# Layer norm statistics, roots and scaling of the last stage shared differently among ScalarE, GpSimd and VectorE

## The edit

- ScalarE takes the statistics of blocks 0 to 7 (`act_statistics`): one pass for the mean, one for the squared deviation, each with an accumulated sum. Blocks 0 to 2 are taken ahead of the last batch's weights, 3 to 7 behind ScalarE's last one-hot.
- VectorE takes those of blocks 8 to 24: 8 to 16 within the last batch, 17 to 24 behind the last merge.
- Roots come in four pieces (blocks 0 to 5, 6 to 12, 13 to 17, 18 to 24): ScalarE takes a square root, VectorE its reciprocal, one Newton step and the shift. Each further `root` stands in ScalarE's program behind the scaling of the piece before. GpSimd's power is gone.
- ScalarE scales blocks 0 to 20, GpSimd 21, VectorE 22 to 24. Blocks 18 to 24 are scaled last (before: 15 to 24). The ScalarE queue issues the store of block 21.
- GpSimd starts on blocks 0 and 1 ahead of its last three arrivals. It divides and adds for blocks 0 to 22, VectorE for 23 and 24, as before.
- In the last batch `alpha` stands in PSUM, and one VectorE operation of `carries` moves behind two others.

```diff
@@ -58,12 +58,12 @@
 OP, OT, OE, OG = 125, 4, 500, 100
 
 PARTS = [(0, 5), (5, 5), (10, 5), (15, 3), (18, 3), (21, 2), (23, 2)]
-FINAL = 15
-OUTS = [(0, 5), (5, 5), (10, 5)]
-BY_ACT, BY_POOL, BY_DVE = (15, 4), (19, 2), (21, 4)
-CHAIN, LATE = 6, 8
-MAGIC = 0x5F3759DF
-NEWTON = 3
+FINAL = 18
+OUTS = [(0, 6), (6, 7), (13, 5)]
+ROOTS = OUTS + [(FINAL, WINDOWS - FINAL)]
+BY_ACT, BY_POOL, BY_DVE = (18, 3), (21, 1), (22, 3)
+ACT_STATS, SOON_STATS = 8, 3
+CHAIN, LATE, SOON = 6, 8, 2
 assert LANES * 2 == GROUPS and NB * B == STEPS and FULL == LANES - 1 and OP * OT == OE and OE * OG == E
...
@@ -249,6 +249,7 @@
         psAB = psC[0:H, 0:2 * B].rearrange("p (s k) -> p s k", k=2)
         psLR = psC[0:BH, 32:32 + 2 * B].rearrange("p (k s) -> p k s", k=2)
         psAl = psC[:, 64:64 + H]
+        alpha_of = lambda b: alpha[:, :] if b < NB - 1 else psC[:, 80:80 + H]
         pair = lambda q: psD[q % 2][:, 0:GE]
...
@@ -450,8 +450,6 @@
             store_out(BY_DVE[0], BY_DVE[1] - 1)
             for lo, hi in ((0, TAIL_SPRAY), (TAIL_SPRAY, TAIL)):
                 sp.dma_start(out[(WINDOWS - 1) * P + lo:(WINDOWS - 1) * P + hi, :], xres[lo:hi, WINDOWS - 1, :]).then_inc(o_st, 16)
-            sp.wait_ge(o_pool, BY_POOL[1])
-            store_out(*BY_POOL)
             sp.wait_ge(o_st, 16 * (len(OUTS) + 5))
...
@@ -511,6 +509,7 @@
             pool.nop(nofuse=True).then_inc(edges_ok, 1)
 
 
+            nc.gpsimd.memset(epsc[:, :], LN_EPS).then_inc(eps_set, 1)
             pool.wait_ge(rec_out, 16)
             pool.wait_ge(gcol_made, 1)
             pool.nop(nofuse=True)
...
@@ -541,13 +540,11 @@
                                                  bass.IndirectOffsetOnAxis(ap=idx[:, g, t:t + 1], axis=0)).then_inc(gath[g % FLIGHT], 16)
                 if g >= BEHIND:
                     arrived(g - BEHIND)
-            for g in range(GROUPS - BEHIND, GROUPS):
-                arrived(g)
-
-
-            def normalise(c):
+
+            def normalise(c, lo=0, hi=WINDOWS):
 
                 w0, n = PARTS[c]
+                w0, n = w0 + lo, min(n, hi) - lo
                 pool.wait_ge(rd_made, c + 1)
                 for w in range(w0, w0 + n):
                     a = accW[:, w, :, 0:D]
...
@@ -557,30 +554,16 @@
                     x_ = xres[:, w, :].rearrange("p (h d) -> p h d", h=H)
                     nc.gpsimd.tensor_tensor(x_, accW[:, w, :, 0:D], x_, ALU.add).then_inc(ysum_made, 1)
 
-            def roots(c):
-
-                w0, n = OUTS[c]
-                ws = slice(w0, w0 + n)
-                pool.wait_ge(mv_made, w0 + n)
-                nc.gpsimd.tensor_scalar(vare[:, ws], mv[:, ws, 1], 1.0, LN_EPS, ALU.mult, ALU.add).then_inc(var_made, 1)
-                nc.gpsimd.tensor_scalar(nmean[:, ws], mv[:, ws, 0], -1.0, 0.0, ALU.mult, ALU.add).then_inc(var_made, 1)
-                pool.wait_ge(var_made, 2 * c + 2)
-                nc.gpsimd.tensor_tensor(rstd[:, ws], vare[:, ws], neghalf[:, ws], ALU.pow).then_inc(pow_made, 1)
-                pool.wait_ge(pow_made, c + 1)
-                nc.gpsimd.tensor_tensor(shift[:, ws], nmean[:, ws], rstd[:, ws], ALU.mult).then_inc(dev_made, 1)
-
-            nc.gpsimd.memset(neghalf[:, :], -0.5).then_inc(neghalf_set, 1)
-            pool.wait_ge(neghalf_set, 1)
-            normalise(0)
+            normalise(0, 0, SOON)
+            for g in range(GROUPS - BEHIND, GROUPS):
+                arrived(g)
+            normalise(0, SOON, PARTS[0][1])
             normalise(1)
-            roots(0)
             normalise(2)
             normalise(3)
-            roots(1)
             normalise(4)
             normalise(5)
-            roots(2)
-            pool.wait_ge(shift_made, 1)
+            pool.wait_ge(shift_made, len(ROOTS))
             for w in range(BY_POOL[0], BY_POOL[0] + BY_POOL[1]):
                 nc.gpsimd.tensor_scalar(xres[:, w, :], xres[:, w, :], rstd[:, w:w + 1], shift[:, w:w + 1], ALU.mult, ALU.add).then_inc(o_pool, 1)
...
@@ -882,7 +865,7 @@
                 act.wait_ge(al_mm, b + 1)
                 if b >= 1:
                     act.wait_ge(acc_scaled, b)
-                nc.scalar.activation(alpha[:, :], psAl, ACT.Exp, scale=-1.0).then_inc(al_made, 1)
+                nc.scalar.activation(alpha_of(b), psAl, ACT.Exp, scale=-1.0).then_inc(al_made, 1)
 
             def weights(b):
                 act.wait_ge(dif_made, b + 1)
...
@@ -904,6 +887,28 @@
                     slot = nc.scalar.snap(s_regs[i], min_val=0, max_val=RING - 1)
                     c_ = nc.scalar.copy(ssx[:, :, i * H:(i + 1) * H], G[:, ds(slot, 1), :, ROW:TROW].rearrange("p a t c -> p (a t) c"))
                 c_.then_inc(ssx_made, 1)
+
+            def act_statistics(w0, w1):
+
+                act.wait_ge(ysum_made, w1)
+                act.wait_ge(z_mm, NB)
+                for w in range(w0, w1):
+                    if w:
+                        act.wait_ge(part_made, 2 * w)
+                    nc.scalar.activation(msd[:, 0, :], xres[:, w, :], ACT.Identity, scale=1.0 / (16 * F), accum_out=part[:, w:w + 1]).then_inc(part_made, 1)
+                    act.wait_ge(part_made, 2 * w + 1)
+                    nc.scalar.activation(msd[:, 1, :], xres[:, w, :], ACT.Square, bias=part[:, w:w + 1], scale=-1.0 / 16, accum_out=mv[:, w, 1:2]).then_inc(part_made, 1)
+                nc.scalar.activation(mv[:, w0:w1, 0], part[:, w0:w1], ACT.Identity, scale=16.0).then_inc(mean_made, 1)
+
+            def root(c):
+
+                w0, n = ROOTS[c]
+                act.wait_ge(eps_set, 1)
+                if w0 < ACT_STATS:
+                    act.wait_ge(part_made, 2 * min(w0 + n, ACT_STATS))
+                if w0 + n > ACT_STATS:
+                    act.wait_ge(mv_made, w0 + n - ACT_STATS)
+                nc.scalar.activation(dev[:, w0:w0 + n], mv[:, w0:w0 + n, 1], ACT.Sqrt, bias=epsc[:, 0:1]).then_inc(sqrt_made, 1)
 
             for s_, n in stored(WINDOWS):
                 act.wait_ge(s_, n)
...
@@ -926,6 +931,8 @@
                             scores_of(b, 6, B)
                         if i == 6:
                             keep_logits(b)
+                        if b == NB - 1 and i == 9:
+                            act_statistics(0, SOON_STATS)
                         if i == 9:
                             weights(b)
                     if b >= 1:
...
@@ -941,14 +948,20 @@
                 for w in range(w0, w0 + n):
                     nc.scalar.activation(xres[:, w, :], xres[:, w, :], ACT.Identity, bias=shift[:, w:w + 1], scale=rstd[:, w:w + 1]).then_inc(o_act, 1)
 
+            act_statistics(SOON_STATS, OUTS[0][1])
+            root(0)
+            act_statistics(OUTS[0][1], ACT_STATS)
             for c, (w0, n) in enumerate(OUTS):
-                act.wait_ge(dev_made, c + 1)
+                act.wait_ge(shift_made, c + 1)
                 finish(w0, n)
-            act.wait_ge(shift_made, 1)
+                root(c + 1)
+            act.wait_ge(shift_made, len(ROOTS))
             finish(*BY_ACT)
-            w0, n = BY_ACT
-            act.wait_ge(o_act, w0 + n)
-            act.dma_start(out[w0 * P:(w0 + n) * P, :].rearrange("(w p) f -> p w f", p=P), xres[:, w0:w0 + n, :]).then_inc(o_st, 16)
+            for w0, n in (BY_ACT, BY_POOL):
+                act.wait_ge(o_act, BY_ACT[0] + BY_ACT[1])
+                if (w0, n) == BY_POOL:
+                    act.wait_ge(o_pool, BY_POOL[1])
+                act.dma_start(out[w0 * P:(w0 + n) * P, :].rearrange("(w p) f -> p w f", p=P), xres[:, w0:w0 + n, :]).then_inc(o_st, 16)
 
 
         @block.vector
...
@@ -1276,12 +1289,12 @@
                     dve.wait_ge(open_kept, b)
                 v.tensor_tensor_scan(o[:, 0, 2:12], lcomb[:, bs], psAB[:, :, 1], o[:, 0, 1:2], ALU.mult, ALU.max).then_inc(open_made, 1)
                 v.tensor_tensor_scan(o[:, 1, 0:B][:, ::-1], rcomb[:, bs][:, ::-1], psAB[:, ::-1, 0], 0.0, ALU.mult, ALU.max).then_inc(open_made, 1)
+                dve.wait_ge(open_made, 2 * b + 2)
+                v.tensor_tensor(LR[:, :, :], o[:, :, 1:B + 1], links[:, :, bs], ALU.mult).then_inc(lr_made, 1)
+                v.tensor_tensor(rise[:, :], o[:, 1, 0:1], o[:, 0, 1:2], ALU.subtract).then_inc(rise_made, 1)
                 if b >= 1:
                     dve.wait_ge(al_mm, b)
                 v.tensor_scalar(ohB[:, :], iota_1[:, :], slotF[:, 1, b:b + 1], None, ALU.is_equal).then_inc(bump_made, 1)
-                dve.wait_ge(open_made, 2 * b + 2)
-                v.tensor_tensor(LR[:, :, :], o[:, :, 1:B + 1], links[:, :, bs], ALU.mult).then_inc(lr_made, 1)
-                v.tensor_tensor(rise[:, :], o[:, 1, 0:1], o[:, 0, 1:2], ALU.subtract).then_inc(rise_made, 1)
                 dve.wait_ge(rise_made, b + 1)
                 v.tensor_scalar(riseD[:, :], ident[0:H, 0:H], rise[:, 0:1], 0.0, ALU.mult, ALU.max).then_inc(bump_made, 1)
...
@@ -1335,7 +1348,7 @@
                 dve.wait_ge(merged, s)
                 if i == 0:
                     dve.wait_ge(al_made, b + 1)
```

(96 more changed lines are left out.)

## What the kernel has to compute

```python
h_all = jnp.einsum('nf,rof->rno', x, W).reshape(r, n, h, d)
h_src, h_dst = h_all[edge_type, src], h_all[edge_type, dst]
scores = einsum('ehd,hd->eh', h_src, attn_src) + einsum('ehd,hd->eh', h_dst, attn_dst)
scores = where(scores > 0, scores, 0.2 * scores)
amax = maximum(segment_max(scores, dst, n), 0.0)
w = exp(scores - amax[dst])
w = w / (segment_sum(w, dst, n) + 1e-12)[dst]
gnn = segment_sum(h_src * w[..., None], dst, n).reshape(n, h * d)
y = x + gnn
out = (y - mean(y)) / sqrt(var(y) + 1e-5)      # over the 256 features
```

## Where the time went without the edit

| what | value |
|---|---|
| time, median of 3 | 719.6 us (718.83 to 721.07) |
| time of the profiled execution | 720.32 us |
| its span | 718.5 us |
| busy over the span | PE 77%, DVE 71%, POOL 58%, ACT 49% |
| 680 to 690 us | DVE 8.76 us, POOL 9.66, ACT 7.04, PE 7.40, granted clock 0.64 |
| 690 to 700 us | DVE 9.29 us, POOL 9.68, ACT 2.57, PE 6.77, granted clock 1.00 |
| 700 to 710 us | DVE 9.11 us, POOL 5.01, ACT 3.27, PE 0 |
| 710 to 718.5 us | DVE 1.10 us, POOL 0.63, ACT 1.38, PE 0, DMA 47% |

### Profiler output for the unedited kernel

One profiled execution on the slowest core, in us unless ns is written; L12 is line 12 of the kernel. 1 busy time (PEld: TensorE's weight loads), 2 busy tenths in 40 slices (PEclk: granted clock), 3 DMA queues, 4 the chain that ended last, 5 costly groups with the idle time before them and its releaser, 6 DMA issues.

```text
span 718.5 us, 13003 instructions
## 1 busy us (share of the span) xinstructions
PE 555.8 (77%) x2807; PEld 399.6 (56%) x2807; DVE 513.6 (71%) x1450; ACT 351.6 (49%) x1177; POOL 414.2 (58%) x465
## 2 busy tenths in 40 slices
PE   7989999994577878777878777877877777778570
PEld 5978899993244555455555545554554545445340
DVE  5955323111568778978898987898789788788885
ACT  4543445545035455536555546454564554645432
POOL 0000100003777777777777777777777777777792
PEclk9999999997559999999999999999999999999886
DMA  7049879975657766767666666677766777664113
GB/s 238 1 197 351 285 273 302 340 289 160 185 148 191 195 169 173 198 182 197 177 177 195 191 192 178 169 192 187 195 176 172 187 191 195 187 162 116 24 51 128
DMA packets 76258, 134.96 MB, mean 188 GB/s; under 512 B 43752, under 2 KB 51085, under 8 KB 73010
## 3 DMA queue, kind: packets, MB, share of 16 engines
q1 hardware_dynamic: 55908, 77.14, 33.4%
q0 software_dynamic: 19168, 55.52, 30.1%
q10 hardware_dynamic: 1104, 1.47, 0.7%
HBM read 100.97 MB, written 33.11 MB: 187 GB/s over the span
## 4 chain that ended last, share of the span: by engine, by line
POOL 32%; issue 25%; PE 20%; DMA 12%; DVE 6%; POOLq 2%; ACT 1%; SPq 1%; DVEq 0%; ACTq 0%
POOL G L540 32%; PE psH L605 14%; DMA G<-table,idx 8%; PE psE L605 3%; DMA xf<-in_xT 3%; PE psH L755 2%; POOLq L536 2%; DVE M L1322 1%; DVE st L1366 1%; DVE accW L1341 1%; DMA table<-hbuf 0%; ACT xres L942 0%; DVE xlo L974 0%; PE psE L723 0%; DVE mv L1369 0%
## 5 line engine op out<-in xcount | busy, mean ns | idle before, releaser
L540 POOL DMA_INDIRECT G<-table,idx x392 | 375.6, 958 | 203.4 <-issue 112.7
L755 PE MATMUL psH<-M,onehot 128*128 128x264 f32 x880 | 256.3, 421 | 69.2 <-DVE M L1322 68.3
L755 PEld LDWEIGHTS psH<-M,onehot 128*128 128x128 f32 x880 | 165.1, 202 | 119.4 <-issue 54.1
L865 ACT ACTIVATE apart<-iota_f,negslot 128x128 f32<-128x128 f32 x440 | 151.9, 393 | 6.7 <-DMA table<-hbuf 3.0
L1322 DVE TENSOR_TENSOR M<-G,psH 128x528 f32<-128x528 f32 x220 | 151.5, 696 | 0.8 <-PE psH L746 0.8
L1341 DVE TENSOR_TENSOR accW<-psH,accW 128x264 f32 x220 | 94.6, 430 | 34.4 <-PE psH L755 24.7
L873 ACT ACTIVATE onehot<-apart 128x256 f32<-128x256 f32 x220 | 88.2, 401 | 7.0 <-PE psH L755 6.9
L905 ACT COPY ssx<-G 128x16 f32 x220 | 29.9, 204 | 109.1 <-POOLq L531 92.0
L605 PE MATMUL psH<-WSh,xh 128*128 128x448 f32 x200 | 74.5, 373 | 3.2 <-ACT WSh L805 2.0
L825 ACT COPY hbuf<-psH 128x448 f32<-128x448 f32 x92 | 49.1, 536 | 52.8 <-PE psH L605 52.8
L605 PE MATMUL psH<-WSl,xh 128*128 128x448 f32 x200 | 74.4, 372 | 0.3 <-DVE WSl L970 0.2
(11 more groups left out here) (181 smaller groups left out, 569.9 us busy)
## 6 DMA issues: line engine op xcount, KB each, us to landing
table<-hbuf SPq DMA_DIRECT2D x22, 1088.0 KB, 5.9
drow<-dst_d SPq DMA_DIRECT2D x22, 640.0 KB, 6.1
sdw<-sdst_d SPq DMA_DIRECT2D x220, 48.0 KB
typ<-typ_d SPq DMA_DIRECT2D x44, 160.0 KB, 6.0
G<-table,idx POOLq DMA_INDIRECT x392
msk<-mask_d SPq DMA_DIRECT2D x22, 160.0 KB
xres<-in_x SPq DMA_DIRECT2D x6, 512.0 KB
xf<-in_xT SPq DMA_DIRECT2D x4, 640.0 KB, 9.9
```

What stands on the lines that cost most here:

```text
L540: nc.gpsimd.indirect_dma_start(G[:, g % RING, t, :], None, table, bass.IndirectOffsetOnAxis(ap=idx[:, g, t:t + 1], axis=0)).then_inc(gath[ ...
L755: mm = nc.tensor.matmul(psP[s % 2][:, 0:ROW], onehot[:, s % HOTS, t, :], M[:, s % MSGS, t, :], start=t == 0, stop=t == T - 1)
L865: a_ = nc.scalar.activation(apart[:, s % 2, t, :], iota_f[:, :], ACT.Abs, bias=negslot[:, s, t:t + 1])
```

## Measured

Change in run time: +0.58%.

The kernel before took 720.34 us (median of 6, 718.83 to 722.04), the changed one 725.59 us (median of 6, 723.66 to 726.63). The ratio is 1.0058, 95% interval 1.0040 to 1.0076: slower, by 4.2 us (2.9 to 5.5); the two medians lie 5.2 us apart, inside that interval. The profiled execution of the changed kernel took 725.47 us with a span of 723.7 us, against 718.5 before, so the profile shows 5.2 us.

A forecast was written before the change was run, and what follows sets the result against it. VectorE's program order was taken as the bound, with a chain of statistics, roots, scaling and stores behind the last merge. Plus 3.5, minus 1.3, plus 0 to 0.8, less up to 0.7 us gave 722.0 us, range 719.4 to 724.4.

The forecast's parts named there:

- ScalarE's order: Behind the last merge: ScalarE's later square roots wait behind its scaling, alternating with VectorE's root pieces; plus 3.5 us.
- the stores: At the end: the last stores shrink from ten blocks to seven, 1.3 us less at 340 GB/s.
- a later last merge: End of the last batch: the last merge, which ended at 700.6 us before, comes 0 to 0.8 us later.
- the last batch: Through the last merge: VectorE bounds; early statistics go, one later statistic (0.55 us) and six root operations (1.25 us) come in.
- The gain at its start: Ahead of the last batch's first message: five statistics of 1.66 us go, of which about 1.0 us shows.
- The strongest way to the other side: Last batch: earlier messages and shorter VectorE operations end the merge 3 us earlier; 718.9 us, no slower than before.
- a freer GpSimd: Beside VectorE: GpSimd without its powers disturbs VectorE less, up to 0.7 us less.

## Review

### Why the prediction had the direction and missed the size

The prediction said 722.0 us with a range of 719.4 to 724.4: 2.4 us more than the 719.6 us of the kernel before that it started from. The median was 725.59 us. The change cost 4.2 us (2.9 to 5.5 by the interval of the ratio), and 0.7 us of the miss is the start, since the kernel before has a median of 720.34 us over six executions. The forecast's sum was 3.5 us for ScalarE's order, 1.3 back at the stores, and 0 to 0.8 for a later last merge. In the profiles the sum is 3.42 us between the last merge and the last shift (the last operation of the layer norm's roots), 0.58 back at GpSimd's last scaling, and 2.37 for the later last merge: 5.2 us. So the later merge was undercounted by 1.6 to 2.4 us, and what came back was overcounted by 0.7.

**The main cause: the square roots stand in ScalarE's program behind its scaling.** Each root piece is ScalarE's square root, then VectorE's reciprocal, Newton step and shift, then ScalarE's scaling. With the square root of the next piece behind the scaling of the last one, VectorE idled 1.69 and 1.88 us behind the last merge and ScalarE 1.12 and 1.16 us, in turns. The last shift came 12.08 us behind the last merge, against 8.66 us in the kernel before. With nothing but the order changed (square roots ahead of the scaling, the last two statistics ahead of the third piece) it came 8.28 us behind, and the kernel took 721.51 us, 1.0011 times the kernel before instead of 1.0058. So this order costs about 3.4 us. The prediction had named this ping-pong, and counted 3.5 us for it at ScalarE's last scaling. There it measured 2.92 us (13.70 us behind the last merge against 10.78); the 3.42 us are at the last shift, which is what the end followed, so the close agreement of the two sizes is luck. The terms as written also add up to 3.3 us and not 3.5, and three blocks at 340 GB/s to 1.2 us and not 1.3, which all but cancel.

**The step that had the wrong path: the stores.** The prediction took the stores for the end and gave 1.3 us back, since seven blocks are stored last and not ten. Nothing came back there; what did come back was 0.58 us of GpSimd's last scaling, which has one block instead of two. In all seven kernels in which GpSimd scaled a block at the end, the kernel before and the changed one among them, the end of the span lay 7.84 to 7.85 us behind GpSimd's last operation, whatever the stores did; their data were through 2.3 us before the end in the kernel before. With 1.2 us of work added to GpSimd behind its last scaling in the changed kernel, for which no store waits, the sync engine's wait behind the landing of the stores grew by 1.1 us (2.9 to 4.0) and the 7.84 us stayed. With GpSimd's last scaling given to ScalarE, the kernel took 721.88 us, 2.8 us less than the changed one, although ScalarE had more to do. By the same distance the end was GpSimd's in the kernel before as well, though no edit was tried on that kernel: what counted in both was the moment of the last shift, plus GpSimd's last scaling, plus 7.84 us. What was visible beforehand: 2.3 us between the last bytes and the end, and the sync engine's wait of 1.7 us behind the landing.

**The step that was mis-sized, and the largest miss: the last batch.** The prediction had the last merge 0 to 0.8 us later; in the profiles it was 2.37 us later. The gain at its start was there: the first message started 1.01 us behind VectorE's last operation for the batch's edge weights instead of 2.29 us. About 0.8 us of the 2.37 lay ahead of the batch in this one execution: that last operation started at 680.1 us, and at 679.3 in the kernel before. In the six kernels of the experiments, with the same order of work up to there, it started at 678.4 to 679.9 us, on both sides of the kernel before, so the 0.8 us are scatter and not the change's; without them the 5.2 us are 4.4, close to the ratio's 4.2. The miss is the first root piece (blocks 0 to 5), which stands inside the batch: six operations priced at 0.207 us each from the stretch where GpSimd is idle, 1.25 us in sum, took 2.64 us in the stretch where GpSimd is busy, 1.4 us more. The four with two inputs in SBUF took 0.54 to 0.60 us each, about as long as one operation of GpSimd (0.6 to 0.7 us). With one of the two inputs moved to PSUM in three of them, those three took 0.17 us beside the same GpSimd work, and the fourth 0.51. With the whole piece moved behind the last merge, where GpSimd idles, it took 1.0 us, 0.17 us for each of the four. The Trainium skill, in SBUF — State Buffer, section Who interferes with whom, says that a VectorE instruction with two SBUF inputs contends with a GpSimd instruction that reads SBUF, and that the one that starts second waits for the whole of the other; the trace agrees, 0.54 to 0.60 us against 0.17.

**How the two parts stand to each other.** They do not simply add. With the first root piece moved behind the last merge, that merge came 2.5 us sooner behind the first message, but the last shift only 0.24 us, and the kernel took 724.41 us: the time went into the same row of scaling and roots on ScalarE. Only with the order mended as well did it count; then the kernel took 719.74 us, 0.9977 times the kernel before (0.9962 to 0.9992). So the change as a whole holds a gain, which the two placements hid. How much of it is due to ScalarE's statistics and how much to fewer Newton steps was not tried.

**The strongest way to the other side** was a batch 3 us quicker through earlier messages and a freer GpSimd. Messages did start 1.3 us sooner behind the weights. The freer GpSimd made no operation of VectorE's shorter (a message took 0.70 us and a merge 0.43, as before), and it was still at work when the root piece's two-input operations came.

### What to carry to other kernels

When two engines hand pieces back and forth, read the program order of each: a short operation that the other engine waits for belongs ahead of the long work, not behind it. Price a small operation from the stretch in which it will run and with the neighbours it will have there, above all a two-input SBUF operation of VectorE beside GpSimd. And before a saving in the last stores is counted, look at what the end of the span follows: if it lies at a fixed distance behind one engine's last operation, that engine's last work must be taken away or brought forward.

### What the runs showed of the hardware

- The end of the span lay 7.84 to 7.85 us behind GpSimd's last operation in seven kernels (for example 710.64 and 718.48 us, 717.49 and 725.33 us). Where GpSimd had been done for over 20 us, it lay 3.45 us behind ScalarE's last scaling. What GpSimd does in that time the trace does not show.
- With the first root piece inside the batch, TensorE sat idle for 1.41 to 2.68 us ahead of the batch's last step. In four of the five kernels that have it there the granted clock was then 0.50 to 0.58 of full speed over the stretch of that step, close to the lower of its two levels (1.2 GHz), and the step's four matmuls took 2.0 to 2.1 us instead of 1.13. So in the kernel with the square roots ahead (columns: stretch and its length, then busy us and instructions of PE, PEld, DVE, ACT and POOL, granted clock, DMA share, GB/s):

```profile
698.00:700.00 2.00, 0.00 (x0) 0.00 (x0) 1.93 (x5) 0.64 (x2) 1.31 (x3) 0.98 0.00 0
700.00:702.50 2.50, 2.10 (x4) 1.17 (x4) 1.28 (x6) 2.42 (x5) 0.00 (x0) 0.50 0.00 0
```

  In the changed kernel's own profile the stretch had 0.68, and the matmuls took 1.27 us. Where the first root piece stands behind the merge, the idle time was 0.87 us, the clock 1.00 and a step 1.13 us. So in those four the root piece inside the batch cost 0.7 to 0.8 us more in matmuls than in the changed kernel's profile.
- ScalarE's two-pass statistics of a block took 1.16 to 1.18 us from one block to the next (two passes of 0.4 to 0.5 us and a read of the accumulator behind each, 0.19 us), VectorE's 0.6 us. The first three cost nothing here: ScalarE had been idle for 0.77 us when the weights' input came.
- ScalarE's table load ahead of the first square root took 1.28 us, and the operations around it followed within 0.02 us. The Trainium skill, in ScalarE: Activation LUTs, section What ACT_TABLE_LOAD costs, has about 1.28 us for the load too, and adds a drain of 1.38 us, which this trace does not show.
